# A graph block on one core: the attention's second half by tiles of nodes, lists ahead of the second weights

## What was changed

Layer 1: a job handles one tile of up to 128 nodes instead of one cut of up to 512 nodes and 128 features. The nodes' q are the stationary operand and `kvblk` the moving one; `kvblk` is block-diagonal per pair of heads with two more columns that hold the sums of k, so a product of 130 columns gives both numerators and denominators with nodes on partitions. VectorE takes the reciprocal of one value per node and head and multiplies with it broadcast over the head's 64 features. There are 10 jobs for 12.

Layers 2 and 3: the result now has nodes on partitions, so one step ahead of each proj a new job "columns" transposes the tile on TensorE (four transposes) and ScalarE copies it back into `mix`; proj is one step later than before. The rows of x are loaded by ScalarE's queue in that job, no longer by SyncE's.

SyncE: in layers 2 and 3 the lists of picked chunks 3 to 12 are all issued first, and the second weights behind them (before: behind the last proj, ahead of the remaining lists).

```diff
@@ -154,12 +154,15 @@
 
 
 
-    ATT_AT = {3 * (i // 2 + 1) + i % 2: i for i in range(len(CUT) * KD)}
-    PROJ_AT = {2: {3 * (t + 1): t for t in range(NT // 2)}, 3: {3 * (t + 1): t + NT // 2 for t in range(NT - NT // 2)}}
+    ATT_AT = {3 * (t // 2 + 1) + t % 2: t for t in range(NT)}
+    COLUMNS_AT = {2: {3 * (t + 1): t for t in range(NT // 2)}, 3: {3 * (t + 1): t + NT // 2 for t in range(NT - NT // 2)}}
+    PROJ_AT = {l: {j + 1: t for j, t in at.items()} for l, at in COLUMNS_AT.items()}
 
     def beside_at(l, j):
         if l == 1 and j in ATT_AT:
             return [("att", ATT_AT[j])]
+        if l > 1 and j in COLUMNS_AT[l]:
+            return [("columns", COLUMNS_AT[l][j])]
         if l > 1 and j in PROJ_AT[l]:
             return [("proj", PROJ_AT[l][j])]
         return []
@@ -359,9 +362,9 @@
 
         short = stage[:, 1:2, :]
         b2g_bc = stage[:, 0, :]
-        kvblk = sb("kvblk", [P, D])
-        ksblk = sb("ksblk", [P, D])
-        k_bias = ksblk[0:1, :]
+
+        kvblk = sb("kvblk", [P, KD, P + 2])
+        k_bias = kvblk[0:1, :, :].rearrange("p k n -> p (k n)")[:, 0:D]
 
         parts = sb("parts", [P, 2, D])
 
@@ -394,7 +397,6 @@
         mv = sb("mv", [P, NT, 2])
         sc = sb("sc", [P, 8, NT])
         edge_sc = sb("edge_sc", [NC, 4])
-        ksum = sb("ksum", [P, KD])
         f_oh = onehot[:, SLOTS - 1, :, :]
         f_rem = sb("f_rem", [P, U])
 
@@ -503,6 +505,8 @@
         kvblk_ready = sem("kvblk_ready")
         nd_done = sem("nd_done")
         att_ready = sem("att_ready")
+        att_turned = sem("att_turned")
+        att_columns = sem("att_columns")
         proj_done = sem("proj_done")
         mix_done = sem("mix_done")
         h_done = sem("h_done")
@@ -562,10 +566,6 @@
         def by_tile(ap):
             return ap.rearrange("p (t n) -> p t n", n=P)
 
-
-        def att_inv(i, tiles):
-            return xT[:, 0:len(tiles), 1024 + (i % 2) * P:1024 + (i % 2 + 1) * P]
-
         def early_bank(l, e):
             if l not in MIXED:
                 return (ps[3], ps[4], ps[6], ps[7])[e % KD]
@@ -590,7 +590,9 @@
         expert_bank = (ps[4], ps[5], ps[2])
         logit_bank = (ps[3], ps[0], ps[1])
 
-        nd_banks = (ps[6], ps[7])
+        def att_bank(b, r):
+
+            return (ps[6], ps[7])[b][0:r, 0:2 * (P + 2)].rearrange("p (a n) -> p a n", a=2)
 
         @block.sync
         def _(sp):
@@ -689,16 +691,9 @@
                 sp.wait_ge(parts_done, JB[l] + 1)
                 sp.dma_start(wp[:, :, :], io["L0_mix_Wp"].rearrange("(k p) n -> p k n", p=P)).then_inc(wp_loaded, 16)
                 sp.dma_start(bp_bc[:, :], io["L0_mix_bp"].rearrange("(a n) -> a n", a=1).to_broadcast([P, D])).then_inc(bp_loaded, 16)
-                q = 3
-                for t in PROJ_AT[l].values():
-                    if t > 0:
-                        sp.wait_ge(mix_done, t)
-                    sp.dma_start(xtile[0:rows(t), :], io["x"][t * P:t * P + rows(t), :]).then_inc(xtile_loaded, 16)
-                    pick_lists(l, [q])
-                    q += 1
-                sp.wait_ge(proj_done, t + 1)
+                pick_lists(l, range(3, NQ))
+                sp.wait_ge(proj_done, max(PROJ_AT[l].values()) + 1)
                 second_weights(l)
-                pick_lists(l, range(q, NQ))
 
             sp.wait_ge(mm1_done, (L - 1) * 4 + 1)
             for e in range(NE):
@@ -1118,27 +1113,26 @@
                 if kind == "blocks":
 
                     v.wait_ge(kv_done, NT)
-                    step(v.memset(kvblk[:, :], 0.0))
-                    step(v.memset(ksblk[:, :], 0.0))
+                    step(v.memset(kvblk[:, :, :], 0.0))
                     for b in range(2):
                         kvp = ps[6 + b][:, 0:2 * (P + 1)].rearrange("p (a e) -> p a e", e=P + 1)
-                        step(v.tensor_copy(ksum[:, 2 * b:2 * b + 2], kvp[:, :, P:].rearrange("p a e -> p (a e)")))
                         for h in range(2):
                             q = slice(h * HD, (h + 1) * HD)
-                            step(v.tensor_copy(by_tile(kvblk[q, :])[:, 2 * b:2 * b + 2, q], kvp[q, :, q]))
-                            for a in range(2 * b, 2 * b + 2):
-                                step(v.tensor_scalar(ksblk[q, a * P + h * HD:a * P + (h + 1) * HD], ones[q, 0:HD], ksum[q, a:a + 1], None, ALU.mult))
+                            v.tensor_copy(kvblk[q, 2 * b:2 * b + 2, q], kvp[q, :, q])
+                            ins = v.tensor_copy(kvblk[q, 2 * b:2 * b + 2, P + h:P + h + 1], kvp[q, :, P:])
+                    step(ins)
                     v.sem_inc(kvblk_ready)
                 if kind == "att":
-                    tiles, f = TILES_OF_CUT[i // KD], i % KD
-                    num, den = nd_banks
-                    w = len(tiles) * P
+                    r = rows(i)
                     v.wait_ge(nd_done, i + 1)
-
-                    if i >= 2:
-                        v.wait_ge(att_ready, i - 1)
-                    step(v.reciprocal(att_inv(i, tiles), by_tile(den[:, 0:w])))
-                    v.tensor_tensor(mix[:, tiles[0]:tiles[-1] + 1, f * P:(f + 1) * P], by_tile(num[:, 0:w]), att_inv(i, tiles), ALU.mult).then_inc(att_ready, 1)
+                    for b in range(2):
+                        ins = v.reciprocal(sc[0:r, b, 0:KD].rearrange("p (a h) -> p a h", a=2), att_bank(b, r)[:, :, P:])
+                    step(ins)
+                    for b in range(2):
+                        ins = v.tensor_tensor(mix[0:r, i, b * 2 * P:(b + 1) * 2 * P].rearrange("p (a h e) -> p a h e", a=2, h=2),
+                                              att_bank(b, r)[:, :, 0:P].rearrange("p a (h e) -> p a h e", h=2),
+                                              sc[0:r, b, 0:KD].rearrange("p (a h) -> p a h", a=2).unsqueeze(3).to_broadcast([r, 2, 2, HD]), ALU.mult)
+                    ins.then_inc(att_ready, 1)
                 if kind == "proj":
                     r = rows(i)
                     v.wait_ge(proj_done, i + 1)
@@ -1549,7 +1543,15 @@
                                      bias=sc[:, 4, fo:fo + 1], scale=sc[:, 3, fo:fo + 1]).then_inc(z_ready, 1)
 
             def beside(l, j):
-                for kind, i in act_jobs[j - 1] if l == 0 else []:
+                for kind, i in act_jobs[j - 1] if l == 0 else beside_at(l, j):
+                    if kind == "columns":
+
+                        if i > 0:
+                            a.wait_ge(mix_done, i)
+                        a.wait_ge(parts_done, JB[l] + 1)
+                        a.dma_start(xtile[0:rows(i), :], io["x"][i * P:i * P + rows(i), :]).then_inc(xtile_loaded, 16)
+                        a.wait_ge(att_turned, i + 1)
+                        a.activation(by_tile(mix[:, i, :])[:, :, 0:rows(i)], by_tile(pick_fold[:, :])[:, :, 0:rows(i)], ACT.Copy).then_inc(att_columns, 1)
                     if kind == "q":
 
                         f, w = i % KD, len(TILES_OF_CUT[i // KD]) * P
@@ -1706,7 +1708,7 @@
                         pe.wait_ge(kvblk_ready, 1)
                         pe.wait_ge(rel_ready, 1)
                     else:
-                        pe.wait_ge(att_ready, QS)
+                        pe.wait_ge(att_ready, NT)
                 if e % KD == 0:
                     pe.wait_ge(flushed, l * (NC + 1) + 3 + whole_at(l, e // KD))
                 if l in MIXED and e <= KD:
@@ -1754,7 +1756,7 @@
                 done = sum(1 for j, e in EARLY_MIXED.items() if e <= KD and j <= fold_step(q))
                 if done:
                     pe.wait_ge(h_copied, early_before(l) + done)
-                done = [i for j in range(1, fold_step(q)) for kind, i in beside_at(l, j)]
+                done = [i for j in range(1, fold_step(q)) for kind, i in beside_at(l, j) if kind != "columns"]
                 if done:
                     pe.wait_ge(att_ready if l == 1 else mix_done, done[-1] + 1)
                 for m in range(KD):
@@ -1867,23 +1869,27 @@
                 if kind == "kv":
                     key_value(i)
                 if kind == "att":
-                    tiles, f = TILES_OF_CUT[i // KD], i % KD
-                    num, den = nd_banks
-                    w = len(tiles) * P
+                    r = rows(i)
                     if i == 0:
                         pe.wait_ge(kvblk_ready, 1)
                     else:
                         pe.wait_ge(att_ready, i)
                     picked_added(l, j)
-                    qT = mix[:, tiles[0]:tiles[-1] + 1, f * P:(f + 1) * P]
-                    mm(by_tile(num[:, 0:w]), kvblk[:, f * P:(f + 1) * P], qT, True, True)
-                    mm(by_tile(den[:, 0:w]), ksblk[:, f * P:(f + 1) * P], qT, True, True).then_inc(nd_done, 1)
+                    for f in range(KD):
+                        ins = mm(att_bank(f // 2, r)[:, f % 2, :], mix[:, i, f * P:f * P + r], kvblk[:, f, :], True, True)
+                    ins.then_inc(nd_done, 1)
+                if kind == "columns":
+                    r = rows(i)
+                    if i > 0:
```

(9 more changed lines are left out.)

## The program it belongs to

```python
# N=1250 nodes, D=512, 40000 edges; 8 heads of 64; L=4 graph layers
xn = _layernorm(x)
# graph layers (on xn), four times:
e = edge_attr @ We + be
m = relu(x[src] + e)
agg = segment_sum(m, dst, N)
h = relu(batchnorm(((1 + eps) * x + agg) @ W1 + b1))
x = relu(h @ W2 + b2)
# linear attention (on xn):
q = elu(xn @ Wq + bq) + 1;  k = elu(xn @ Wk + bk) + 1;  v = xn @ Wv + bv
kv = einsum('bshd,bshe->bhde', k, v)
z = 1.0 / einsum('bshd,bhd->bsh', q, k.sum(axis=1))
out = einsum('bshd,bhde,bsh->bshe', q, kv, z)
mix = out @ Wp + bp
# x = x + graph + mix, then a router and eight experts
```

## The kernel as it stood

| | |
|---|---|
| median of 3 runs | 1851.73 us (1843.27 to 1853.01) |
| the profiled execution | 1856.45 us, span 1854.7 us |
| TensorE busy | 1553.3 us (84%) |
| VectorE busy | 1301.4 us (70%) |
| GpSimd busy | 1104.6 us (60%) |
| ScalarE busy | 890.3 us (48%) |
| chain that ended last | PE 37%, POOL 22%, DVE 12%, issue 11%, DMA 10%, ACT 7% |

### Profiler output for the unedited kernel

How to read it: one execution, slowest core, us unless ns; L and a number is a source line. 1 busy time by engine, 2 the same in 40 slices (tenths; PEclk the granted TensorE clock), 3 DMA queues, 4 the chain that set the end, 5 groups by cost and what they waited for, 6 DMA issues and landing times.

```text
span 1854.7 us, 20844 instructions
## 1 busy us (share of the span) xinstructions
PE 1553.3 (84%) x6466; PEld 664.0 (36%) x6466; DVE 1301.4 (70%) x2402; ACT 890.3 (48%) x990; POOL 1104.6 (60%) x1073
## 2 busy tenths in 40 slices
PE   2677888867797888898898999999889989998694
PEld 2233333322342333333342333334433333334372
DVE  6688877778346999777546887776458878775533
ACT  1444444445304556666405666665146656663220
POOL 4777777777035667777035777774157777760122
PEclk8897998888898999999999999999999999998797
DMA  6776666677246767777257887774478887766244
GB/s 222 195 201 184 192 195 195 195 219 224 62 141 191 203 195 211 210 214 209 60 163 218 233 238 234 222 217 119 142 218 230 233 248 223 224 171 228 106 121 158
DMA packets 119351, 355.35 MB, mean 192 GB/s; under 512 B 19760, under 2 KB 24200, under 8 KB 118981
## 3 DMA queue, kind: packets, MB, share of 16 engines
q0 software_dynamic: 83600, 274.01, 51.9%
q1 hardware_dynamic: 35637, 79.95, 13.5%
HBM read 333.93 MB, written 19.95 MB: 191 GB/s over the span
## 4 chain that ended last, share of the span: by engine, by line
PE 37%; POOL 22%; DVE 12%; issue 11%; DMA 10%; ACT 7%; DVEq 1%; SPq 0%; POOLq 0%; ACTq 0%
PE ps L1622 34%; POOL ring L745 20%; DVE ring L928 6%; ACT ring L1453 6%; DMA zT<-slot_table 4%; DMA ring<-x_table,idxT 3%; PE ps L1687 2%; DMA x_table<-ring 2%; DVE xT L1140 1%; POOL ring L795 1%; DVE lg L975 1%; DMA mix<-in_edge_weight 1%; ACT zT L1548 0%; PE ps L2037 0%; POOL ring L804 0%
## 5 line engine op out<-in xcount | busy, mean ns | idle before, releaser
L745 POOL DMA_INDIRECT ring<-x_table,idxT x1014 | 1055.5, 1041 | 557.9 <-issue 294.0
L928 DVE SCALAR_TENSOR_TENSOR ring<-we_bc,wT,ring 128x512 f32<-128x512 f32 x1014 | 687.8, 747 | 83.4 <-DMA ring<-x_table,idxT 78.5
L1453 ACT ACTIVATE ring<-ring 128x3072 f32<-128x3072 f32 x161 | 444.6, 2761 | 345.8 <-DVE ring L928 345.6
L1622 PE MATMUL ps<-ring,onehot 128*32 128x512 f32 x2028 | 366.3, 658 | 169.5 <-ACT ring L1453 165.7
L1622 PE MATMUL ps<-ring,zT 126*128 126x512 f32 x720 | 338.3, 600 | 3.7 <-DVE zT L1000 3.7
L1496 ACT ACTIVATE ring<-ps 128x512 f32<-128x512 f32 x228 | 129.7, 601 | 232.0 <-PE ps L1622 231.9
L975 DVE TENSOR_REDUCE lg<-ps 128x128 f32<-128x512 f32 x208 | 143.0, 687 | 113.8 <-PE ps L1687 61.7
L1622 PE MATMUL ps<-ring 128*32 128x512 f32 (+3 forms) x708 | 216.7, 531 | 5.6 <-DVE aggT L1289 5.6
L1622 PEld LDWEIGHTS ps<-ring,onehot 128*32 128x32 f32 x2028 | 72.8, 113 | 376.2 <-ACT ring L1453 231.6
L1622 PEld LDWEIGHTS ps<-ring,zT 126*128 126x128 f32 x720 | 127.4, 191 | 129.9 <-issue 110.5
L1622 PE MATMUL ps<-w,zT 128*125 128x512 f32 (+2 forms) x320 | 146.9, 623 | 22.1 <-ACT zT L1548 22.1
(11 more groups left out here) (283 smaller groups left out, 1235.8 us busy)
## 6 DMA issues: line engine op xcount, KB each, us to landing
zT<-slot_table SPq DMA_DIRECT2D x36, 625.0 KB
ring<-x_table,idxT POOLq DMA_INDIRECT x1014, 3.8
w<-in_L_gnn_W SPq DMA_DIRECT2D x8, 1024.0 KB, 13.0
ring<-in_L_ffn_W SPq DMA_DIRECT2D x16, 512.0 KB, 9.7
x_table<-ring SPq DMA_DIRECT2D x30, 250.0 KB
x_table<-ring SPq DMA_DIRECT2D x17, 256.0 KB
y_table<-aggT SPq DMA_DIRECT2D x17, 256.0 KB, 2.0
ring<-in_x SPq DMA_DIRECT2D x1, 2304.0 KB
```

Source lines behind the costliest of these rows:

```text
L745: gp.indirect_dma_start(out=to, out_offset=None, in_=table[:, :], in_offset=bass.IndirectOffsetOnAxis(ap=idx, axis=0)).then_inc(done, 16)
L928: ins = v.scalar_tensor_tensor(out=at[:, u, :], in0=we_bc[:, :], scalar=wT[:, c, u:u + 1], in1=at[:, u, :], op0=ALU.mult, op1=ALU.add)
L1453: a.activation(at, at, ACT.Relu).then_inc(relu_done, 1)
L1622: return nc.tensor.matmul(o, lhsT, rhs, start=start, stop=stop)
```

## A guess before measuring

The prediction took VectorE to limit layer 1's attention half, busy 142.59 of 154 us. Its sum was 1851.7 - 9.5 (layer 1) + 3 (transposes in layers 2 and 3) = about 1845 us, range 1835 to 1856 us.

## Timing with the edit

New time over old: 1.0077, so slower.

The changed kernel is slower: 1861.94 us median of 15 runs (1854.88 to 1873.13) against 1851.73 us of the kernel before (15 runs), a ratio of 1.0077 with a 95% interval of 1.0055 to 1.0099.

The account below looks back on a forecast made before the run.

Parts of the forecast that it names:

- Layer 1: Layer 1's attention half: without 33.8 us of VectorE reciprocals, 105 gathers take about 145 us, 9 to 10 less than 154.
- TensorE's part in layer 1: Layer 1: forty 130-column products replace twenty-four of up to 512, probably bound by their weight loads; nothing counted.
- about half, 3 us: Layers 2 and 3: forty added transposes, 6.6 us of TensorE, charged about half since GpSimd issues near its own pace.
- The reasons given for that charge: Layers 2 and 3: TensorE fullest, 38.88 of 40 and 48.55 of 50 us; GpSimd issues 38 gathers in 50 us.
- The way to a slower kernel that was named: TensorE holds layer 1, only 4 us back; transposes and longer chain cost 10 us: 1858 us; slower given 0.12.
- The smaller set-up of the blocks: End of layer 0: the smaller set-up of the blocks is worth under 1 us.
- The second weights behind the lists: Layers 2 and 3: a megabyte of traffic moves near the layer's end, in time for the dense part: nothing either way.

## Afterwards

### Why the prediction was wrong

The prediction was 1845 us, in a range of 1835 to 1856 us, faster; the kernel took 1861.94 us, slower than the 1851.73 us before. In what follows a step is one gathered chunk, a step 3q is one whose number is divisible by three, and the stretches of layers 2 and 3 that hold the attention's jobs are measured from the relu of step 3 to that of step 20.

The main cause of the outcome: the change moved the product with Wp, 3.60 us of TensorE, from steps 3q to steps 3q+1 of layers 2 and 3. In step 3q the product stood in time in which TensorE would otherwise have waited for the relu, so it cost little there. In step 3q+1 it holds VectorE, which runs its program in order and may not start the next chunk's edge terms before it has added the product's result. With them the relu, the sums and the release of the ring's slots come late: over the jobs' steps of layer 2 the gathers on GpSimd waited 0.3 us for TensorE before and 12.7 us in the changed kernel, while the stretch grew by 11.3 us. Moving the product by that one step in the kernel before, with nothing else changed, took it to 1867.02 us, 1.0100 times its time (1.0056 to 1.0143). Putting the product back at 3q in the changed kernel, with all its new work kept, gave 1845.05 us, 0.9951 times the time before (0.9923 to 0.9979), and those waits of GpSimd fell to 0.9 us.

- Layer 1, predicted 9 to 10 us faster as VectorE's 33.8 us of reciprocals go: about right. From the relu of step 1 to that of step 20, which holds all the jobs in both kernels, it took 166.5 us before and 157.7 us after, 8.8 less; up to step 17 VectorE was busy 104.9 instead of 129.6 us. The Trainium skill, "VectorE: DVE Perf Modes", section "First, the fixed hardware budget", says that the reciprocal is an iterative divide with a repeat count of 8. By that rule it is dear per element; the trace agrees, 3354 ns for 128x512 against 692 ns for a multiply of that shape.
- TensorE's part in layer 1, predicted as nothing either way: up to step 17 it was busy 122.9 us before and 111.9 after. The products themselves took 21.2 us before and 10.6 us after; one of 130 columns took 274 ns and its weight load 190 ns, so they were not bound by their weight loads as was supposed. This did no harm.
- Layers 2 and 3, where 6.6 us of added transposes were charged at "about half, 3 us": this step failed. The stretches of those jobs grew by 11.3 and 9.5 us. The prediction priced the work that was added, the transposes, and put the place of the work that was moved, the product, at nothing without a reason. The transposes cost little: without them and their copies the two stretches took 146.2 and 143.3 us, with them 144.9 and 144.9. The whole kernel without them took 1861.9 us, at a ratio of 1.0054 (1.0025 to 1.0083) against 1.0077 (1.0055 to 1.0099) with them, so up to a few us of theirs stay open.
- The reasons given for that charge were that TensorE is the fullest engine there and that GpSimd issues near its own pace. Both were read rightly from the rows, but as averages over the steps. Within a period of three steps of the changed kernel TensorE waited for a relu in one and was waited for in the next, and that took GpSimd off its pace.
- The way to a slower kernel that was named had a total of 1858 us, near the outcome, but by luck and not by its mechanism. It had layer 1 return only 4 us (8.8 came back) and a longer chain that TensorE's fold of the picked sums waits for. No wait of TensorE for VectorE shows in those steps of the changed kernel. The wait is VectorE's, for TensorE: 11.5 us in five waits in layer 2, and 11.4 us when the product alone was moved.
- The smaller set-up of the blocks, predicted at under 1 us: layer 1 began 3.6 us earlier (first relu at 571.5 us against 575.2), but so it did in the kernel before with only the product moved, which has the old set-up (571.5), so no gain from the set-up is shown.
- The second weights behind the lists, predicted as nothing: no loss of theirs is seen. From the relu of step 20 to that of step 37, layer 2 took 133.4 us before and 133.6 after, layer 3 133.1 and 134.9. The dense part between the last relu of layer 2 and the first of layer 3 took 101.6 us before and 103.3 after, and 99.6 to 107.4 us over the traces of all six kernels, so nothing is shown there either way. With the loads put back as before, the changed kernel took 1861.51 us, near its own 1861.94, at a ratio of 1.0033 (1.0004 to 1.0063); up to a few us of the loads stay open.
- Missed as well: a new gap of TensorE also costs clock. It was idle 2.35 us in step 3q, and the 4.40 us of work behind that ran at a granted clock of 0.61. Over the jobs' steps the mean granted clock was 0.95 in both layers, against 0.97 and 1.00 before, and 1.00 and 0.99 with the product put back at 3q. In the middle of layer 2 three steps with such a stretch took 26.9 us and three without 25.2, against 22.9 to 23.0 before, so roughly 2.3 us of a period's loss are the waits and 1.7 us the clock. The clock did not fall behind every such gap: in each of the two layers it fell behind four of five, of 2.3 to 2.8 us. No run keeps the gaps and leaves out the lower clock altogether, so the two are told apart only by these periods.

### What to carry to other kernels

In a software pipeline of engines that run in order, price a job by its step, not by the busy share of its engine: find the step in which the engine waits for another one, and read whether the consumer reaches the result before or after it is there. When a change adds a stage ahead of a job, keep the job where it stood and move the new stage, even by a whole period. A diff that shifts a job "by one step" deserves a term of its own in the sum.

### What the runs showed of the hardware

A wait of TensorE of 2.35 us was followed by work at the lower clock: the granted clock of the next 4.40 us was 0.61, and ten sums took 1.98 us in place of 1.48. Each such stretch cost the layer 1.3 to 1.7 us: the jobs' steps took 146.2 us with five of them (layer 2 without the transposes), 144.9 with four (the changed kernel) and 143.3 with three (layer 3 with the product moved alone). So a small gap that recurs can cost most of its own length again.

The length of the gap alone does not tell whether the clock falls. In layer 2 of the changed kernel a wait of 2.31 us before 1068.69 us was followed by ten sums in 1.48 us, at full clock, and one of 2.31 us before 1093.92 us by ten sums in 2.51 us. With the product put back at 3q, waits of 3.61 us in layer 2 and 3.36 us in layer 3 were followed by ten sums in 1.48 us. Why the clock fell behind some gaps and not behind others is open.
